# Wide and narrow Gram products in turn, on one Trainium2 core

**Profiler page.** The page is one execution under the profiler, slowest core; times in us unless marked ns, Lnnn a source line. Parts: engine busy times, 40 slices in busy tenths (PEclk is TensorE's granted clock), DMA queues, the critical chain, the costliest instruction groups (busy, mean ns, idle before and its releaser), DMA issues.

```text
span 238.9 us, 20824 instructions
## 1 busy us (share of the span) xinstructions
PE 219.0 (92%) x9224; PEld 212.3 (89%) x9224; DVE 174.7 (73%) x674; ACT 123.1 (52%) x239; POOL 67.9 (28%) x488
## 2 busy tenths in 40 slices
PE   2883699999999999999999999999999999999970
PEld 2673599999999999999999999999999999999960
DVE  0230278796969697896969696987969696978974
ACT  3540065564819284654729183645648192846540
POOL 1000070331507060422407070513315070704221
PEclk9997589999999999999999999999999999999997
DMA  6999038999999999999999999999999999999124
GB/s 226 400 414 361 11 126 350 413 346 390 394 412 395 398 395 402 396 396 399 361 397 393 413 387 409 377 402 409 361 419 366 396 401 402 384 402 376 74 108 173
DMA packets 21180, 83.83 MB, mean 351 GB/s; under 512 B 2352, under 2 KB 2608, under 8 KB 21168
## 3 DMA queue, kind: packets, MB, share of 16 engines
q1 hardware_dynamic: 21168, 83.70, 90.1%
HBM read 67.17 MB, written 16.52 MB: 350 GB/s over the span
## 4 chain that ended last, share of the span: by engine, by line
PE 87%; DMA 4%; issue 3%; DVE 3%; SPq 1%; ACT 0%; DVEq 0%
PE flip_ps L197 46%; PE wide_ps L209 27%; PE narrow_ps L216 15%; DMA x_rows<-x_dram 4%; DVE triangles L288 2%; SPq L147 1%; DVE corner L298 1%; DVE columns L276 0%; ACT x_flipped L236 0%; DVEq L44 0%; DVE triangles L309 0%
## 5 line engine op out<-in xcount | busy, mean ns | idle before, releaser
L197 PE MATMUL flip_ps<-ident,x_rows 128*128 128x128 f32 x1032 | 119.1, 276 | 5.8 <-DMA x_rows<-x_dram 5.2
L197 PEld LDWEIGHTS flip_ps<-ident,x_rows 128*128 128x128 f32 x1032 | 113.7, 141 | 7.8 <-issue 5.4
L136 POOL COPY triangles<-corner 128x10 f32<-128x10 f32 (+30 forms) x482 | 67.2, 200 | 165.1 <-DVE corner L298 165.1
L236 ACT ACTIVATE x_flipped<-flip_ps 128x512 f32<-128x512 f32 x192 | 101.4, 599 | 14.8 <-PE flip_ps L197 14.7
L288 DVE STREAM_TRANSPOSE triangles<-columns 128x64 f32<-128x64 f32 x496 | 72.4, 209 | 1.7 <-ACT columns L245 1.1
L276 DVE COPY columns<-wide_ps 128x504 f32<-128x504 f32 x64 | 43.7, 683 | 40.7 <-PE wide_ps L209 39.2
L245 ACT ACTIVATE columns<-narrow_ps 128x496 f32<-128x496 f32 x32 | 18.7, 585 | 94.2 <-PE narrow_ps L216 94.2
L209 PE MATMUL wide_ps<-x_flipped 128*32 128x63 f32 x4096 | 65.0, 222 | 2.2 <-issue 1.6
L209 PEld LDWEIGHTS wide_ps<-x_flipped 128*32 128x32 f32 x4096 | 60.0, 112 | 6.4 <-ACT x_flipped L236 2.5
L265 DVE COPY x_flipped<-flip_ps 128x512 f32<-128x512 f32 x64 | 43.9, 686 | 15.9 <-PE flip_ps L197 13.6
L216 PE MATMUL narrow_ps<-x_flipped 128*32 128x31 f32 x4096 | 43.7, 199 | 4.4 <-issue 4.4
(11 more groups left out here) (2 smaller groups left out, 0.2 us busy)
## 6 DMA issues: line engine op xcount, KB each, us to landing
x_rows<-x_dram SPq DMA_DIRECT2D x128, 512.0 KB, 7.1
out_dram<-triangles SPq DMA_DIRECT2D x15, 1008.0 KB, 10.1
out_dram<-triangles SPq DMA_DIRECT2D x1, 444.0 KB, 2.5
out_dram<-triangles SPq DMA_DIRECT2D x1, 316.0 KB, 2.3
out_dram<-triangles SPq DMA_DIRECT2D x1, 248.0 KB, 2.5
x_rows<-x_dram SPq DMA_DIRECT2D x1, 64.0 KB, 4.2
```

What stands on the lines that cost most here:

```text
L136: m = pool.tensor_copy(*packed(parity, c))
L197: t = pe.transpose(flip_ps[:, at:at + P], x_rows[:, l, j, :], ident[:, :])
L236: act.activation(*flips_of(n), ACT.Copy).then_inc(flip_by_act, 1)
```

**Starting point.**

| | before |
|---|---|
| time, median of 3 runs (lowest to highest) | 240.28 us (240.25 to 240.76) |
| the profiled execution: its own time, and the span of its profile | 240.72 us, 238.9 us |
| mean granted TensorE clock, as a share of full | 0.972 |
| busy: TensorE, VectorE, ScalarE, GpSimd | 92%, 73%, 52%, 28% of the span |
| chain that ended last, by engine | TensorE 87%, DMA 4%, issue 3%, VectorE 3% |
| DMA, mean over the span | 351 GB/s; share of its queue 90.1% |
| TensorE's flips (1032), wide (4096), narrow (4096) | 119.1, 65.0, 43.7 us busy |
| a load of 512 KB of x, issue to landing (median) | 7.1 us |
| the last set's three stores, issued one after another on SyncE's queue | from 234.50 us on, 1.84 us |

**Computes.**

```python
x = 0.00021031 + 1.00007 * normal(2048, 64, 128)      # float32
_IU, _JU = np.triu_indices(64, k=1)
gram = jnp.einsum('bfd,bgd->bfg', x, x)
return gram[:, _IU, _JU]                              # (2048, 2016)
```

**Modification.** In each half, TensorE now makes the four wide products of a lot and then the four narrow ones, and goes on to the next lot. The narrow products have one PSUM bank for each half. The waits for the flips' copies and for free banks no longer stand at the head of what needs them: those of the first half stand before the last lot of flips, those of the second half before the last eighth of the first half's products, the one for the second wide bank after three eighths of the second half, and those for the next set's first flips before the last eighth of the second half. On VectorE the wait for the store of two sets ago moves from the corner to the first rows. At the end, the last corner's store is issued ahead of that of the last squares, and ScalarE packs 17 of the last corner's columns in place of 14 (GpSimd 14 in place of 17).

```diff
-        narrow_ps = ps("narrow_ps", [P, LOT * HALF])
+        narrow_ps = ps("narrow_ps", [P, HALVES, LOT * HALF])
...
-        LONG = HALF + 14
+        LONG = HALF + 17
...
-            sp.wait_ge(squares_done, SETS * SQUARES)
-            store(SETS - 1, row_start[HALF // 2], row_start[HALF])
             sp.wait_ge(corner_packed, SETS)
             sp.wait_ge(long_packed, 1)
             store(SETS - 1, row_start[HALF], TRI)
+            sp.wait_ge(squares_done, SETS * SQUARES)
+            store(SETS - 1, row_start[HALF // 2], row_start[HALF])
...
             for i in range(2):
                 sp.wait_ge(stored[i], 16 * (SETS // 2 + (LAST_PARTS - 1 if i else 0)))
         @block.tensor
         def _(pe):
-            def flip(s, lots):
+            def lot_ready(s, l):
+                pe.wait_ge(x_loaded[l], (s + 1) * 16)
+            def bank_free(s, n):
+                if first(s) and n < RING:
+                    return
+                if n % RING == RING - 1:
+                    pe.wait_ge(flip_by_dve, s * DVE_BANKS + n // RING)
+                else:
+                    pe.wait_ge(flip_by_act, s * ACT_BANKS + ((n // RING - 1) * (RING - 1) + n % RING + 1))
+            def flip(s, n):
+                for j in range(n % BANKS * PER_BANK, (n % BANKS + 1) * PER_BANK):
+                    at = (n % RING * PER_BANK + j % PER_BANK) * P
+                    t = pe.transpose(flip_ps[:, at:at + P], x_rows[:, n // BANKS, j, :], ident[:, :])
+                t.then_inc(flip_in_psum, 1)
+            def flip_lots(s, lots):
                 for l in lots:
-                    pe.wait_ge(x_loaded[l], (s + 1) * 16)
-                    for i in range(BANKS):
-                        n = l * BANKS + i
-                        if not (first(s) and n < RING):
-                            if n % RING == RING - 1:
-                                pe.wait_ge(flip_by_dve, s * DVE_BANKS + n // RING)
-                            else:
-                                pe.wait_ge(flip_by_act, s * ACT_BANKS + ((n // RING - 1) * (RING - 1) + n % RING + 1))
-                        for j in range(i * PER_BANK, (i + 1) * PER_BANK):
-                            at = (n % RING * PER_BANK + j % PER_BANK) * P
-                            t = pe.transpose(flip_ps[:, at:at + P], x_rows[:, l, j, :], ident[:, :])
-                        t.then_inc(flip_in_psum, 1)
-            def gram(s, e):
-                at = x_flipped[:, e].rearrange("d q (b f) -> d q b f", f=F)
-                pe.wait_ge(flip_by_act, s * ACT_BANKS + (e + 1) * (ACT_BANKS // HALVES))
-                pe.wait_ge(flip_by_dve, s * DVE_BANKS + (e + 1) * (DVE_BANKS // HALVES))
-                for i in range(WIDE_BANKS):
-                    pe.wait_ge(wide_moved, s * (HALVES * WIDE_BANKS) + (e * WIDE_BANKS + i + 1))
-                    for p in range(i * LOT // WIDE_BANKS, (i + 1) * LOT // WIDE_BANKS):
-                        for q in range(QUADS):
-                            rows = at[:, q, p, :]
-                            m = pe.matmul(wide_ps[q * HALF:(q + 1) * HALF, p * F:p * F + WIDE],
-                                          rows[:, HALF:], rows[:, :WIDE], start=True, stop=True)
-                    m.then_inc(wide_in_psum, 1)
-                pe.wait_ge(narrow_moved, s * HALVES + (e + 1))
-                for p in range(LOT):
+                    lot_ready(s, l)
+                    for n in range(l * BANKS, (l + 1) * BANKS):
+                        bank_free(s, n)
+                        flip(s, n)
+            def rows_of(e):
+                return x_flipped[:, e].rearrange("d q (b f) -> d q b f", f=F)
+            def products(e, packs):
+                for p in packs:
                     for q in range(QUADS):
-                        rows = at[:, q, p, :]
-                        m = pe.matmul(narrow_ps[q * HALF:(q + 1) * HALF, p * HALF:p * HALF + NARROW],
+                        rows = rows_of(e)[:, q, p, :]
+                        m = pe.matmul(wide_ps[q * HALF:(q + 1) * HALF, p * F:p * F + WIDE],
+                                      rows[:, HALF:], rows[:, :WIDE], start=True, stop=True)
+                    if p % PART == PART - 1:
+                        m.then_inc(wide_in_psum, 1)
+                    for q in range(QUADS):
+                        rows = rows_of(e)[:, q, p, :]
+                        m = pe.matmul(narrow_ps[q * HALF:(q + 1) * HALF, e, p * HALF:p * HALF + NARROW],
                                       rows[:, :HALF], rows[:, :NARROW], start=True, stop=True)
-                m.then_inc(narrow_in_psum, 1)
+                if packs.stop == LOT:
+                    m.then_inc(narrow_in_psum, 1)
+            def first_half_ready(s):
+                pe.wait_ge(flip_by_act, s * ACT_BANKS + ACT_BANKS // HALVES)
+                pe.wait_ge(flip_by_dve, s * DVE_BANKS + DVE_BANKS // HALVES)
+                pe.wait_ge(wide_moved, s * (HALVES * WIDE_BANKS) + 1)
+                pe.wait_ge(narrow_moved, s * HALVES + 1)
+            def second_half_ready(s):
+                pe.wait_ge(flip_by_act, (s + 1) * ACT_BANKS)
+                pe.wait_ge(flip_by_dve, (s + 1) * DVE_BANKS)
+                pe.wait_ge(wide_moved, s * (HALVES * WIDE_BANKS) + 2)
+            def second_bank_free(s):
+                pe.wait_ge(wide_moved, s * (HALVES * WIDE_BANKS) + 3)
+            MIDDLE, LATE = LOT * 3 // 8, LOT * 7 // 8
             pe.wait_ge(ident_ready, 1)
-            flip(0, range(0, 1))
+            flip_lots(0, range(0, 1))
             with pe.Fori(0, SETS) as s:
-                flip(s, range(1, LOTS))
-                gram(s, 0)
-                gram(s, 1)
-                flip(s + 1, range(0, 1))
+                flip_lots(s, range(1, LOTS - 1))
+                first_half_ready(s)
+                flip_lots(s, range(LOTS - 1, LOTS))
+                products(0, range(0, LATE))
+                second_half_ready(s)
+                products(0, range(LATE, LOT))
+                products(1, range(0, MIDDLE))
+                second_bank_free(s)
+                products(1, range(MIDDLE, LATE))
+                lot_ready(s + 1, 0)
+                for n in range(BANKS):
+                    bank_free(s + 1, n)
+                products(1, range(LATE, LOT))
+                for n in range(BANKS):
+                    flip(s + 1, n)
         @block.scalar
         def _(act):
...
                     act.wait_ge(squares_done, (s - 1) * SQUARES)
                 to = columns[parity][:, :NARROW, e * LOT:(e + 1) * LOT]
-                products = narrow_ps[:, :].rearrange("r (k c) -> r c k", c=HALF)[:, :NARROW, :]
+                products = narrow_ps[:, e].rearrange("r (k c) -> r c k", c=HALF)[:, :NARROW, :]
                 act.activation(to, products, ACT.Copy).then_inc(narrow_moved, 1)
             def body(s, parity):
...
                 return dve.transpose(to, rows)
             def corner_out(s, parity):
-                dve.wait_ge(wide_moved, (s + 1) * (HALVES * WIDE_BANKS) + 2)
+                dve.wait_ge(wide_moved, (s + 1) * (HALVES * WIDE_BANKS) + 1)
                 if not (isinstance(s, int) and s < 2):
                     dve.wait_ge(corner_packed, s - 1)
-                    dve.wait_ge(stored[parity], (s - parity) * (16 // 2))
                 cols = columns[parity][:, NARROW + HALF:, :]
                 for a, b in ((0, HALF // 2), (HALF // 2, HALF - 1)):
                     t = dve.transpose(corner[parity][:, a:b, :], cols[:, a:b, :])
...
                     n = 2 * i
                     if n == 0:
                         dve.wait_ge(narrow_moved, (s + 1) * HALVES + 1)
+                        if not (isinstance(s, int) and s < 2):
+                            dve.wait_ge(stored[parity], (s - parity) * (16 // 2))
                     if n < NARROW - 1:
                         turn(parity, n, n + 1, place(n, False), place(n + 1, False))
                     else:
...
                 wide_out(s, parity, 0)
                 wide_out(s, parity, 1)
-            dve.memset(triangles[0][:, :PAD], 0.0).then_inc(wide_moved, WIDE_BANKS)
+            dve.memset(triangles[0][:, :PAD], 0.0).then_inc(wide_moved, 1)
             dve.memset(triangles[1][:, :PAD], 0.0).then_inc(narrow_moved, 1)
             over_sets(dve, body)
             corner_out(SETS - 1, 1)
```

More of the change, by code:

```diff
@@ L93, in first @@
             return isinstance(s, int) and s == 0
-        def last(s):
-            return isinstance(s, int) and s == SETS - 1
         BEYOND = 1
@@ L103, in build_gram_triangle @@
         WIDE_BANKS = 2
+        PART = LOT // WIDE_BANKS
         SQUARES = HALF // 2
-        LONG = HALF + 14
+        LONG = HALF + 17
         LAST_PARTS = 3
@@ L116, in flips_of, with wide_of @@
             return rows[:, :, flips], lot[:, :, flips]
+        def wide_of(parity, e, i):
+            at = e * LOT + i * PART
+            products = wide_ps[:, i * BANK:(i + 1) * BANK]
+            return (columns[parity][:, NARROW:, at:at + PART],
```

(2 more changed lines are left out.)

**Outcome.** New time over old: 1.027, so slower.

The kernel after takes 245.98 us (median of four, 245.78 to 247.71) where the kernel before takes 240.27 us in the same runs. By the medians it is 5.7 us slower. Two more executions of the kernel after are on record, at 247.09 and 248.81 us; with them the mean of six is 246.89 us, against a mean of 240.39 us before, and that is the recorded ratio of 1.027, 95% interval 1.021 to 1.033. Its profiled execution took 247.71 us itself, with a span of 245.9 us.

A forecast was written before the change was run, and what follows sets the result against it. TensorE was taken to set the pace, with DMA engines as full but loads no wait. 240.3 - 3.2 - 1.6 + 1.1 - 0.3 = 236.3, rounded towards the before to 236.8 us; range 232.0 to 240.4 in eight cases of ten.

The forecast's parts named there:

- waits moved forward: Between TensorE's last flip and first product, 0.17 us idle goes; with shorter pauses 0.2 us a set, 3.2 us for 16.
- products in turn: In TensorE's products, part of the narrow ones' probable weight loads may hide behind wide neighbours: 0.1 us a set, 1.6 us.
- VectorE's tail: At the kernel's end, the last wide and narrow products end together, so VectorE's closing work starts 1.1 us later.
- a store: At the kernel's end, the corner's store goes ahead of the squares', so one issue of 0.3 us leaves the end.
- the case that it named for a slower kernel: TensorE's array stalls under alternating widths, 5 ns for each of 64 pairs a set, 5 us; 243 us total; slower 0.19.
- loads to be no limit up to small gains: DMA loads land 7.1 us after issue, are used some 12 us after it; could fall 5 us behind before TensorE waits.
- feared one beyond: Full overlap of narrow products' extra cost, 0.8 us a set, would run into the full DMA engines (share 1.01).

**Why the prediction was wrong.**

The forecast was 236.8 us, 3.5 us faster; measured were 245.98 us, 5.7 us slower than before. The main cause is one that the forecast had only for the last set: with wide and narrow products in turn, the last wide product of every set is finished only at the end of the products. VectorE, which copies it and then turns the corner and six rows before its first copy of flips, is therefore about 1.1 us later in its program when the next flips begin, and TensorE, after 28 of 64 flips, stops for the bank that this copy frees. The flips of a set take 7.53 us in place of 7.13. With 15 such stretches that is 15 x 0.40 = 6.0 us, and the end is 1.07 us longer for the same lateness: 7.1 us. Against it stand 15 x 0.06 = 0.9 us that the products got shorter. The sum is 6.2 us; the measured difference is 5.7 us between the medians, 6.5 between the means with the two further executions. With only VectorE's order changed, so that the flip copy came ahead of the rows, the kernel took 240.55 us against 239.67 of before and the stop was gone; with only VectorE's last copy made late in the kernel before, it took 248.53 us against 239.67 and the stop was there.

Of the forecast's own terms, another missed by as much. It had -3.2 us for waits moved forward, -1.6 for products in turn, +1.1 for VectorE's tail and -0.3 for a store, -4.0 in all, and nothing for the flips. The traces give +6.0 for the flips, +3.0 for the waits (15 x 0.20), -3.75 for the turns (15 x 0.25), +1.07 for the tail and nothing for the store, +6.3 in all. So without the lateness in VectorE's program the change comes out about even by the terms (+0.2), and not 3.5 us faster; with VectorE's order changed it took 0.9 us more than before.

VectorE's part in the kernel before, in the set whose 64 flips run from 124.14 us on, 0.109 us apart:

```profile
123.15 0.68 DVE L276 COPY columns<-wide_ps 128x504 f32<-128x504 f32 x1 [0.20 <-PE wide_ps L209]
...
123.96 1.27 DVE L298 STREAM_TRANSPOSE corner<-columns 128x512 f32<-128x512 f32 x2
...
126.14 0.69 DVE L265 COPY x_flipped<-flip_ps 128x512 f32<-128x512 f32 x1
```

Point by point:

- **"Added at the end: VectorE's tail starts 1.1 us later."** Right, to the tenth (1.07 us), and it held the key to the rest. The same 1.1 us comes at the end of every set, and the step that failed is that I followed it there only in the last set. The rows to look for were VectorE's in the kernel before: its copy of the last wide bank ended at 123.83, 0.3 us ahead of the next flips at 124.14, and its flip copy ended at 126.83, where TensorE asked for that bank 28 flips of 0.109 us after 124.14, at 127.2. The slack was 0.4 us. With the change the corner starts 1.0 us later against the flips, VectorE makes up 0.2 or 0.3 us of it where it had paused, and the flip copy ends 3.4 us behind the first flip in place of 2.7: 0.7 late, 0.4 of it covered, 0.34 lost in every set. The flip after the stop is followed by the next in 0.165 us in place of 0.109, and that makes the 0.40.
- **"The stop between the last flip and the first product goes, 0.17 us, with others 0.2 us a set."** Wrong. From the start of the last flip to that of the first wide product it is 0.20 us in all seven kernels traced (before, after and five variants), whether the waits stand there or not; a flip that follows a flip starts after 0.109 us. The profile's "ACT x_flipped" named a wait that ended last, not one that cost anything. The Trainium skill, "TensorEngine Tiling (Array Packing)", section Key Properties, says that changing the tiling mode drains TensorE; the 0.20 us agrees with that, since flips use the whole array and products 32 columns at a time, but the page gives no size and no run here separates a drain from another cost of the switch.
- **Moving the waits forward** did not save, it cost. With the turns kept and the waits put back, the products took 5.89 us in place of 6.08 a set; with products apart and the waits inside them, 6.37 in place of 6.14. In the kernel after, TensorE's starts show a step of 0.19 us before the last eighth of the first half and one of 0.17 us before the last eighth of the second, in a stream that otherwise starts a product record every 11 ns (a product leaves two records). Only the second is an addition: with the waits at the heads there is one step too, of 0.19 us, at the change of halves, and in the kernel after it is gone from there. With the products apart it is the same, one step of 0.23 us before and two of 0.24 and 0.25 with the waits inside. So a set pays for one such place more, at the waits that used to stand in front of the next flips. At this second step nothing was outstanding in the trace that its waits ask for. Each such place holds two or three register instructions that work out a wait's value from the loop's counter; a single wait after three eighths of the second half shows no step. That these register instructions are the cost, and that the switch to the flips hides them where the waits stand at the head, fits all seven traces but was not tried by itself.
- **"Part of the weight loads hides behind a wide neighbour, 0.1 us a set."** The direction was right and the size too small: the turns save 0.25 us a set (5.89 against 6.14, waits at the heads in both). The reading behind it was off. It took the 1.78 us of a half's wide products for 32 groups of four, 56 ns each; but the 128 records are 64 products, so there are 16 groups of four products, of 111 ns (and 32 pairs of a wide and a narrow group a set, not 64, in the case that it named for a slower kernel: at 5 ns each 2.6 us and not 5). Sixteen rounds of narrow products were taken to last 1.34 us, but that held a step of 0.23 us at the change of halves; inside, eight narrow records take 67 ns and eight wide ones 110, and a mixed round takes 173.5 in place of 177. From its first to its last product a half takes 2.78 us in turns and 2.89 apart, from that and from uneven starts where wide gives way to narrow; the step at the change of halves is 0.19 us in place of 0.23. Twice 0.11 and 0.04 make the 0.25.
- **"One issue of a store leaves the end, 0.3 us."** It did not show. From the end of the last squares to the end it is 3.43 us before (235.49 to 238.92) and 3.45 us after (242.46 to 245.91). The store that is now last is the one of 316 KB, which took 3.0 us to land, where the last before had 248 KB and took 2.5.
- **DMA.** The forecast took loads to be no limit up to small gains, and feared one beyond. At a gain of 0.25 us a set they are none: with the lateness removed and the waits back at the heads, the kernel took 237.16 us against 240.40, at 401 GB/s from 100 to 200 us against 393. The 0.8 us a set at which the forecast feared them was not reached, so it stays open.

The strongest way to the other side was named as a slower array under alternating widths, 243 us. The array was not slower; with widths in turn and the waits at the heads its products were the shortest of all. What the account leaves over: with VectorE's order alone changed, the terms give +0.2 us over before (1.07 - 0.9) and 0.9 were measured (ratio 1.003 to 1.008), with the waits alone put back they give +3.1 and 3.9 were measured. With both edits, VectorE's order and the waits at the heads, they give -2.7 and -3.2 were measured. These 0.5 to 0.8 us are not assigned, but the first set alone differs by that much from one trace to another: up to the second set's flips it takes 29.9 to 31.2 us. In its products TensorE stands for 3.6 to 4.3 us, again for 1.2 to 3.0, and in five of seven traces a third time for 0.6 to 2.1. The profile's page lists a DMA queue "q8 instruction" of four packets; in all seven traces these are packets of 16 KB that move between 17.8 and 31.9 us and at no other time, and each of the 19 stops ends 1.2 to 1.5 us after one of them has ended. So the stops look like waits for instructions in the first pass through the loop; no run here tries that.

**What to carry to other kernels.**

When a change reorders what one engine makes, list for each consumer when its last piece arrives, before and after, and follow the lateness through that consumer's program to the next thing that the first engine needs from it; that slack, here 0.4 us plus 0.2 to 0.3 us of pauses, is the number to compare with, and it is worth looking at even for an engine that is idle a quarter of the time. A lateness seen at the end of a loop is in every turn of it. A short stop that the profile puts down to a wait is only worth removing if the step between the two instructions is longer than the same step without that wait; and if waits with computed values are what makes a step, as the traces suggest, they are cheapest where the engine has to pause anyway. A wait that is moved is worth counting as a place: here one more place inside the products cost 0.20 us a set.

**What the runs showed of the hardware.**

- The step from a flip of 128x128 to the first product of 32 columns is 0.20 us, against 0.109 us from flip to flip; from the last product to the first flip it is 0.13 us, in the kernel before and with its last wide copy made late 0.13 to 0.15. The 0.20 us are the same with and without waits at that place.
- A place with two or three register instructions for waits, in a stream of product records that start 6 to 40 ns apart, goes with a step of 0.17 to 0.25 us, also where what is waited for was long done.
- From 100 to 200 us a DMA share of 1.00 to 1.01 was read at 384, 393 and 401 GB/s in three kernels of the same transfers. The share was full at each of them and did not show that more was left.
- In the first pass through the loop TensorE stood two or three times, for 0.6 to 4.3 us. All 19 such stops of seven traces ended 1.2 to 1.5 us after one of the four 16 KB packets of the queue "q8 instruction".
